# A GNN kernel on one core: the second node stage asks for its tables two pairs of chunks ahead of its stores

## The diff under test

SyncE's order of issue in the second node stage. Before, it was: loads of pair 0; then for each further pair p the loads of p and the stores of p-1. Now it is: loads of pairs 0 and 1; then for each further pair p the loads of p and the stores of p-2; the stores of the last two pairs stand at the end. No wait, no buffer and no transfer differs, and the other engines' programs are the same.

```diff
-            load_a(0, 0)
-            load_a(1, 1)
-            with sp.Fori(0, NC // 2 - 1) as q:
-                load_a(q * 2 + 2, 0)
-                load_a(q * 2 + 3, 1)
-                store_a(q * 2, 0)
-                store_a(q * 2 + 1, 1)
-            store_a(NC - 2, 0)
-            store_a(NC - 1, 1)
+            for c in range(0, 4, 2):
+                load_a(c, 0)
+                load_a(c + 1, 1)
+            with sp.Fori(2, NC // 2) as q:
+                load_a(q * 2, 0)
+                load_a(q * 2 + 1, 1)
+                store_a(q * 2 - 4, 0)
+                store_a(q * 2 - 3, 1)
+            for c in range(NC - 4, NC, 2):
+                store_a(c, 0)
+                store_a(c + 1, 1)
```

## The program it belongs to

```python
def _L1_gnn_ref(h, edge_index, edge_attr, distances, atom_z, node_mult, ...):
    ...
    msg = gate * h[dst] * (cw * mj)[:, None]
    agg = jax.ops.segment_sum(msg, src, num_segments=N)
    tot = jax.ops.segment_sum(mj, src, num_segments=N)
    agg = agg / jnp.clip(tot, 1e-08, None)[:, None]
    x = h + agg
    mu = jnp.mean(x, axis=-1, keepdims=True)
    var = jnp.mean(jnp.square(x - mu), axis=-1, keepdims=True)
    return (x - mu) / jnp.sqrt(var + LN_EPS) * gamma + beta
...
x = _layernorm(x + _L0_gnn_ref(...), axis=-1)
x = _layernorm(x + _L1_gnn_ref(...), axis=-1)
x = _layernorm(x + _L2_gnn_ref(...), axis=-1)
x = _layernorm(x + _L3_gnn_ref(...), axis=-1)
```

## Baseline

| | |
|---|---|
| time, median of 3 | 4207.9 us (4206.36 to 4210.23) |
| profiled execution, its own time | 4206.54 us |
| its span | 4204.8 us |
| TensorE busy | 2192.7 us (52%) |
| VectorE busy | 2481.3 us (59%) |
| ScalarE busy | 669.0 us (16%) |
| GpSimd busy | 1858.3 us (44%) |
| mean granted TensorE clock | 0.591 |
| TensorE L1314, 224 matmuls (the first of each chunk's sums) | 39.1 us busy, 321.7 us idle before |
| `ACC<-agg` on SyncE, 112 loads of 350 KB | 5.2 us from issue to landing |

### Profiler output for the unedited kernel

The page is one execution under the profiler, slowest core; times in us unless marked ns, Lnnn a source line. Parts: engine busy times, 40 slices in busy tenths (PEclk is TensorE's granted clock), DMA queues, the critical chain, the costliest instruction groups (busy, mean ns, idle before and its releaser), DMA issues.

```text
span 4204.8 us, 67872 instructions
## 1 busy us (share of the span) xinstructions
PE 2192.7 (52%) x17349; PEld 1822.9 (43%) x17350; DVE 2481.3 (59%) x6799; ACT 669.0 (16%) x1652; POOL 1858.3 (44%) x1973
## 2 busy tenths in 40 slices
PE   3667999600576777744444452234468842334520
PEld 2456999600465556532222232233457731233310
DVE  6454555588776667734333345555577755556788
ACT  1400000155221111202222220000023310000021
POOL 0267776300588888840000006777700047777200
PEclk9855555555556666766666675555555555555765
DMA  4734443211678889831111211111101111111013
GB/s 117 244 95 121 120 112 96 69 59 49 142 129 144 151 156 169 158 63 68 68 71 71 75 60 23 19 19 19 18 19 30 30 26 19 19 19 18 6 33 59
DMA packets 593862, 313.56 MB, mean 75 GB/s; under 512 B 481512, under 2 KB 547095, under 8 KB 593784
## 3 DMA queue, kind: packets, MB, share of 16 engines
q1 hardware_dynamic: 499144, 266.59, 23.3%
q0 software_dynamic: 94080, 45.66, 9.7%
q10 hardware_dynamic: 560, 0.40, 0.0%
HBM read 185.76 MB, written 126.71 MB: 74 GB/s over the span
## 4 chain that ended last, share of the span: by engine, by line
DVE 14%; DMA 12%; issue 11%; PE 10%; POOL 5%; ACT 2%; DVEq 1%; POOLq 1%; SPq 1%; ACTq 0%
DMA A<-tab,idx 11%; POOL A L728 4%; PE psum L1319 4%; PE psum L1370 2%; DMA ACC<-agg 2%; DVE A L1860 1%; PE psum L1331 1%; DVE A L1857 1%; PE psum L1418 1%; ACT A L1061 1%; PE psum L1314 1%; PE psum L1342 1%; DVE A L1868 1%; POOL idx L718 1%; ACT X L1090 1%
## 5 line engine op out<-in xcount | busy, mean ns | idle before, releaser
L728 POOL DMA_INDIRECT A<-tab,idx x1176 | 1141.3, 971 | 419.0 <-issue 283.2
L819 POOL DMA_INDIRECT agg<-ACC x392 | 613.4, 1565 | 152.9 <-issue 131.2
L1808 DVE TENSOR_TENSOR ACC<-ACC,psum 128x98 f32 (+5 forms) x1176 | 357.5, 304 | 371.9 <-PE psum L1219 189.1
L1219 PE MATMUL psum<-A 128*128 128x49 f32 x2320 | 523.0, 414 | 68.6 <-DVE A L1781 43.0
L1219 PEld LDWEIGHTS psum<-A 128*128 128x128 f32 x2320 | 505.6, 330 | 86.0 <-DVE A L1781 55.7
L1370 PE MATMUL psum<-A,oneh 128*128 128x48 bf16 x6960 | 346.5, 214 | 364.4 <-DVE A L1798 360.2
L718 POOL COPY idx<-gsrc 128x4 int32 (+1 forms) x294 | 60.3, 205 | 1048.6 <-issue 693.6
L1370 PEld LDWEIGHTS psum<-A,oneh 128*128 128x128 bf16 x6960 | 323.6, 116 | 377.1 <-issue 377.1
L1367 PE MATMUL psum<-oneb,oneh 128*128 128x1 bf16 x1160 | 176.7, 179 | 356.7 <-DVE A L1798 354.2
L1367 PEld LDWEIGHTS psum<-oneb,oneh 128*128 128x128 bf16 x1160 | 137.8, 119 | 370.4 <-issue 340.5
L1784 DVE TENSOR_SCALAR oneh<-iota,relc 128x256 bf16<-128x256 f16 (+2 forms) x784 | 203.9, 328 | 102.3 <-DVE ACC L1808 62.6
(11 more groups left out here) (314 smaller groups left out, 4145.6 us busy)
## 6 DMA issues: line engine op xcount, KB each, us to landing
agg<-A SPq DMA_DIRECT2D x196, 200.0 KB
ACC<-agg SPq DMA_DIRECT2D x112, 350.0 KB, 5.2
A<-srcrow SPq DMA_DIRECT2D x49, 512.0 KB
A<-tab,idx POOLq DMA_INDIRECT x1176, 2.4
tab<-ACC SPq DMA_DIRECT2D x49, 324.0 KB, 2.2
tabh<-oneh SPq DMA_DIRECT2D x28, 504.0 KB, 2.9
A<-relrow SPq DMA_DIRECT2D x49, 256.0 KB
ACC<-tabh SPq DMA_DIRECT2D x15, 720.0 KB
```

The costliest lines, as they stand in the source:

```text
L728: pool.indirect_dma_start(to(g * Q + k), None, table[:, :], bass.IndirectOffsetOnAxis(ap=idx[:, g, k:k + 1], axis=0)).then_inc(s_ga[g * Q ...
L819: pool.indirect_dma_start(aggs[k][:, :], bass.IndirectOffsetOnAxis(ap=tgt[o][:, k:k + 1], axis=0), osum[o][:, k, 0:C1], None, compute_op=A ...
L1219: mm = pe.matmul(psum[:, 2 * g + k // 2, at:at + C0], oneh0[:, g * Q + k, tile[w]], gat[:, g * Q + k, 0:C0], start=True, stop=True)
L1808: link(V.tensor_tensor(a, a, ps, ALU.add))
```

## On the chip

New time over old: 0.9274, so faster.

The changed kernel takes 3902.8 us (median of 4 runs, 3900.59 to 3904.77), the kernel before 4208.2 us in the same comparison: a ratio of 0.9274, 95% interval 0.9258 to 0.929, or 305 us less. By the spans of the two profiled executions it is 4204.8 - 3903.0 = 301.8 us. The lines of the changed kernel are numbered two higher from the diff on: L2050 of before is L2052 now, L1314 is L1316.

A forecast was written before the change was run, and what follows sets the result against it. The prediction took the loads, held in SyncE's queue behind stores waiting for ScalarE's cast, to bound the stage. From 4208 us it took 277 us for the wait and 5 us for TensorE's clock: 3926 us, range 3898 to 3962.

The forecast's parts named there:

- the term for TensorE's clock: TensorE's sums in the second node stage may run at a higher granted clock: 5 us added, up to some 25 us.
- What bounded the stage: Loads in SyncE's queue, held behind stores waiting for ScalarE's cast, cost TensorE about 23.0 us a turn, 275.5 us in all.
- Where the sums would start: TensorE's sums wait only for VectorE's read of the previous pair's PSUM, ending at 2193.22 in the turn shown.
- The slack of the loads: The next pair's parts, there at 2216.30, are wanted at 2221.6: 5.3 us of slack, so loads leave the path.
- the 35 us set aside for longer landings: Loads running beside stores land later, eating the slack first, then up to 3 us a turn, 35 us in all.
- The wait: Twelve turns of the stage each lose 23.1 us of TensorE's wait for loads, 277 us in all.
- The way to slower: Sums stay held, stores land 5 us later and hold up `stg`: 60 us more, 4268 us; chance of slower 0.015.

## Afterwards

### Why the prediction was right, and where a term was too small

The prediction was 3926 us with a range of 3898 to 3962; measured were 3902.8 us, inside it, near the low end. Its mechanism held; the term for TensorE's clock was too small by a factor of about six.

**What bounded the stage: right.** The forecast held that TensorE waited about 23 us in each of 12 turns for loads that stood, in one queue, behind stores waiting for ScalarE's cast. This is the main cause of the measured gain, and it is shown from both sides. With the stores moved to ScalarE's queue and the loads left in their old order the kernel took 3904.2 us, against 4201.3 us for the kernel before in that comparison. With the same move, but the stores' waits left in SyncE's queue, each with a copy of 64 bytes behind it, it took 4211.7 us. The transfers themselves cost nothing that can be seen: all 28 stores were out of the queue in both.

**Where the sums would start: right.** They were put at VectorE's read of the PSUM, 10.3 us into the turn (2193.22 - 2182.92). Measured, in the turn from 2008.35 us with the sums from 2018.76 us: 10.4 us.

**The slack of the loads: there, but smaller.** The forecast let the loads go out 2.4 us ahead of the turn that needs them, and so gave them 5.3 us of slack. Measured, they go out 0.56 us into it, at 2008.91 us. In the kernel before 7.37 us passed from the first of them to TensorE's start; counted so, they are there at 2008.91 + 7.37 = 2016.3 for a start at 2018.76, which leaves an estimated 2.5 us. The difference of 2.8 us is, but for 0.2 us, the shorter turn itself (25.8, not 28.4 us). Loads and stores do not meet here, as the loads follow the stores in the queue: the median load landed after 5.2 us in the stage in both kernels, so nothing of the 35 us set aside for longer landings was paid. In the run with the stores on ScalarE's queue they do meet, and a store landed after 4.0 us instead of 2.2 us.

**The clock: the term that was too small.** The forecast kept the 18.07 us from the start of the sums to VectorE's next turn and added an estimated 5 us for the whole kernel, up to some 25 us in its range. Measured, this stretch is 15.06 to 15.42 us in 11 of the 12 turns and 17.3 us in the first, which takes 31.8 us from the 12 turns together. Before, TensorE stood about 23 us ahead of the sums and, in the turn looked at, ran their first 6.4 us at a granted clock of 0.50, 1.2 GHz; now it comes from another piece of work and has 0.98 to 1.00. That this is the clock, and not the order of anything, is shown by a run of the kernel before in which matmuls of no use filled TensorE's wait: the loads were as late as ever, the stretch was 15.06 us in all 12 turns, at clock 1.00 in the one looked at, and the kernel took 4168.3 us against 4201.3, that is 33 us less. The Trainium skill, page "TensorE: Matmul & The Clock Gate", section "HAM oscillation — how this bites in real kernels", describes this: where each piece of work is followed by a wait for a DMA, the array falls back to the low clock and the next piece starts slow. By that rule, this trace agrees, with 6.4 us at 0.50 behind the wait.

**The sum.** The two parts add up over the 12 turns: up to the start of the sums they took 393.9 us and now take 123.9 us, which is 270.0 us for the wait, and from there on 216.8 and 185.0 us, which is 31.8 us for the clock; together 301.8 us, the difference of the two spans (305 us by the medians). The forecast had 277 and 5 us. The wait was put 7 us too high, as the one turn that was read, 51.45 us, is the longest of the 12, with a mean of 50.9. The clock was worth more than even the 25 us that the range left for it; that the result still lay inside the range is in part luck, from this offset and from the 8 us by which the low end of the range, 3898 us, lay under 4208 - 277 - 25 = 3906 us. The size was missed because a wait that is taken away also speeds up the work that stood behind it.

**What bounds the stage now.** A chain of VectorE and TensorE: of a turn of 25.8 us VectorE has the first 5.7 us (2008.35 to 2014.05) and TensorE the other 20.1. TensorE is busy for 296.5 of 370 us. It still stands 4.6 us in each turn for VectorE, 59.3 us in 13 waits, and the matmuls behind that pause are slow again:

```profile
2014.00:2018.80 4.80, 4.75 (x9) 2.58 (x9) 2.90 (x6) 0.11 (x1) 0.00 (x0) 0.50 0.88 332
```

The granted clock is 0.50 there; the eight matmuls take 4.2 to 4.85 us in the changed kernel, where the same shape takes 2.42 us at the high clock. Whether filling that pause would pay was not tried.

**The way to slower** was a stage held by something that the loads hid, with stores that land later and hold up the buffer `stg`. It did not show: TensorE has no wait for a DMA in the stage, VectorE waited once for a store, for 1.0 us, and the stages behind take some 1685 us in both kernels.

### What to carry to other kernels

In a queue that issues in program order, look at what each DMA waits for and at what the ones behind it wait for: here loads whose buffer was free stood behind stores whose data came at the end of the turn, and 28 waits in the wrong place cost 7% of the kernel. Either put the loads ahead by as many turns as the buffers allow or give the stores a queue of their own: each took about 7% off the kernel before of its own comparison (ratios 0.927 and 0.930), and the second, where loads and stores meet, took 10 us more for the stage. Size the gain by the chain that remains, over all turns and not by one, and add what the clock gives back: read the granted clock at the head of the work behind the wait.

### What the runs showed of the hardware

- Moving 28 stores to a second queue was worth 297 us, nearly the whole gain, though it put no byte in a different place. The Trainium skill, page "DMA: Bandwidth & Descriptors", section "Issuing engines are not separate DMA queues", says that spreading DMAs over issuing engines only saves the time to initiate them, "which is usually small relative to the DMA itself". This trace is in line with streams that share the DMA engines (a store beside loads landed after 4.0 us instead of 2.2 us). The sentence on the saving speaks of initiating a DMA; what was saved here was something else, the wait for a semaphore in the queue ahead of it, and that was not small: 597.4 us of waiting in the kernel before.
- Matmuls of no use made the kernel faster: 1200 of them, in 12 waits of about 23 us, gave 33 us back.
- Behind a pause of 4.6 us the granted clock was 0.50 in the changed kernel (2014.0 to 2018.8 us), although TensorE had run at 1.00 just before (2003.3 to 2009.4 us). In the kernel before, the same matmuls behind the same pause took 4.05 us instead of 4.85, at 0.61.
